# Steps 3 and 4 of an eight-core attention kernel: exponentials, output halves and value projections in another order

## The chip, the cores and the metric

The kernel runs on the 8 cores of one Trainium2 chip. Each core does the same work on its own eighth of the batch (8 graphs of 128 nodes with 384 features), and no core talks to another. The metric is the time of one execution on the device in microseconds (us), which is the time of the slowest core. Each core has a TensorE for matrix products (PE in the rows, PEld for its weight loads), a VectorE (DVE), a ScalarE (ACT), a GpSimd (POOL) and a SyncE (SP), which here only issues transfers. Each engine works through its own list of instructions in order; the lists meet in semaphores.

## The reference

Two graph transformer layers follow each other, each inside a residual connection and a layer norm. All inputs are float32.

```python
x = layernorm(x + L0(x, adj))     # 12 heads of 32, softmax(q k^T * 384**-0.5 + adj), a projection Wo, bo
x = layernorm(x + L1(x, adj))     # 8 heads of 48, q, k, v with biases, softmax(... + adj), wo, bo
# inside L1:
#   x = rmsnorm(x + attn_out, alpha1, gamma1)
#   x = rmsnorm(x + silu(x @ w1 + b1) @ w2 + b2, alpha2, gamma2)   # 384 -> 1536 -> 384
```

In L0 a row of scores that is zero everywhere gives zero attention weights; that is why the largest absolute score of each row is taken (`largest`, L884).

## The kernel before

**Precision.** Every matrix product on the long path is made of three: each float32 operand is split into a high half (rounded to the format of TensorE) and a low half (the rest), and high*high, high*low and low*high are summed in PSUM (`PARTS`). So each projected or attended tile needs two evacuations: ScalarE copies the high half, and VectorE subtracts it from the PSUM bank to get the low half. The value tiles `v` are not split; VectorE adds the bias and writes them once (`evacuate`, L846 for layer 0, L848 and L850 for layer 1).

**Steps.** The attention part runs 16 steps: steps 0 to 7 are layer 0, one graph each (12 heads, three PSUM banks of transposed weights), steps 8 to 15 are layer 1 (8 heads, two banks). Projections are made for groups of four graphs, four groups in all (phases 0 to 3), and are spread over the steps. X, K, Q and V in the lists stand for the transposed input, the keys, the queries and the values; V(1,2) is the value tile of the third graph of phase 1, first used in step 6. Four lists by step say where a projection stands: `EARLY`, `MIDDLE`, `BEFORE`, `AFTER`. The same lists are walked by TensorE (which makes the product), ScalarE (high halves) and VectorE (low halves and value tiles).

**TensorE in step n** (L609 to L629): `EARLY[n]`; the scores of step n+1 (`score`, L496), which need all of `copy_pT(n)` of the step before; `MIDDLE[n]`; the output product of step n-1 (`output`, L539), which waits for the low half of the attended tile (`o_low_done`); `BEFORE[n]`; the transposes of the normalised weights (`turn_probs`, L509), bank by bank, each waiting for GpSimd's `probs_ready` and for VectorE's `s_read` of step n+1; `AFTER[n]`; the attention product (`attend`, L523 and L529), which waits bank by bank for ScalarE's copies. TensorE may only write a projection's bank when VectorE has evacuated an earlier one (`free_bank`), and a key projection of a phase waits for all three low halves of that phase's X.

**ScalarE in step n** (L757 to L801): the first exponentials of step n+1, `EXPS_FIRST[n]` twelfths of its heads (8, in step 1: 4); high halves of `MIDDLE` and `BEFORE`; the copies of the transposed weights to SBUF (`copy_pT`, L698), which the attention product reads; the remaining exponentials; high halves of `AFTER`; the high half of the attended tile (`high_o`, L705), which waits for `attend(n)`; and the high half of a weight matrix that has been loaded (`high_w`, L658), in step 4 that of Q1. Before its first exponential in step 4 it also scales a bias column (L771).

**VectorE in step n** (L990 to L1021): low halves of `EARLY`; scores plus adjacency with the row maximum (`add_adjacency`, L875, 12 or 8 instructions); residual and moments of step n-1 (L909 to L922, in layer 1 L916 and L917); `MIDDLE`; the low half of a weight matrix; `BEFORE`; in layer 0 `largest(n+1)`; `weigh(n+1)`, the reciprocals of the row sums (L892 and in layer 0 L896), which waits for the last exponential of step n+1; `AFTER`; and the low half of the attended tile (`low_o`, L901), which waits for `high_o`.

**GpSimd in step n**: `finish(n-1)`, the end of the norm (L1108 to L1122); `normalise(n+1)` (L1095), which multiplies the exponentials by the weights, bank by bank, and waits for `weigh(n+1)`; `add_bo(n+1)` (L1088). The X transposes of phase 2 in step 5 wait for `finish(3)`.

After step 15 come the gated feed-forward products (L573, L593) and the stores. The orders are written out by hand; no planner changes them.

Of the kernel before, what the change touches and what calls it, by code (L numbers as in the profile page):

```python
# [28 lines left out]
STEPS = 2 * N  # L29
# [18 lines left out]
EARLY, MIDDLE, BEFORE, AFTER = ({s: [] for s in range(STEPS)} for _ in range(4))  # L48
# [5 lines left out]
        EARLY[s0], BEFORE[s0], AFTER[s0] = [("X", ph, c) for c in range(DC)], [("K", ph, 0), ("K", ph, 1)], [("K", ph, 2)]  # L54
    MIDDLE[s0 + 1], BEFORE[s0 + 1] = [("Q", ph, 0)], [("Q", ph, 1), ("Q", ph, 2)]

for slots, ph in (((AFTER[1], MIDDLE[3], BEFORE[4], AFTER[4]), 1), ((MIDDLE[7], AFTER[7], BEFORE[8], AFTER[8]), 2),
                  ((AFTER[10], AFTER[11], MIDDLE[12], AFTER[12]), 3)):
    for g in range(G):
        slots[g].append(("V", ph, g))  # L60
# [11 lines left out]
HELD = 5  # L72
WARM_UP = 14

EXPS_FIRST = [4 if n == 1 else 8 for n in range(STEPS)]

GATE = [[5, 0, 6, 1, 7, 2, 8, 3, 9, 4, 10, 11], list(range(FC))]
GATE_NO = [{m: t * FC + k for k, m in enumerate(GATE[t])} for t in range(GROUPS)]
# [3 lines left out]
def at_least(eng, sem, value):  # L82

    if value > 0:
        eng.wait_ge(sem, value)
# [17 lines left out]
def build(nc, x, x_turned, adj_in, q0, k0, v0, bv0, o0, bo0, q1, bq1, k1, bk1, v1, bv1, o1, bo1,  # L103
# [6 lines left out]
    def of(n):  # L110
        return layers[n // N]
# [5 lines left out]
    with ExitStack() as ctx:  # L117
# [533 lines left out]
        def _(act):  # L651
# [49 lines left out]
            def high_o(n):  # L701
                act.wait_ge(pv_ready, n + 1)

                at_least(act, op_ready, n)
                act.activation(oT[:, HIGH, :, :].rearrange("p c k -> p (c k)"), o_bank[:, 0:D],  # L705
                               ACT.Copy).then_inc(o_high_done, 1)
# [50 lines left out]
            for n in range(STEPS):  # L757
                done = 0

                def exps(twelfths):  # L760
                    nonlocal done
                    if n + 1 < STEPS:
                        upto = of(n + 1).heads * twelfths // 12
                        for h in range(done, upto):
                            exp(n + 1, h)
                        done = upto

                if n == G:

                    act.wait_ge(vectors_loaded[1], 16 * 7)  # L770
                    act.activation(bqs_c[:, :], bq_c[:, :], ACT.Copy, scale=layer1.scale).then_inc(bias_scaled, 1)  # L771
                    act.wait_ge(bias_scaled, 1)
                for use in EARLY[n]:
                    high(*use)
                exps(EXPS_FIRST[n])
                for use in MIDDLE[n]:
                    if use[0] != "V":
                        high(*use)
                for m in HELD_EARLY.get(n, []):
                    hold(m)  # L780
                for use in BEFORE[n]:
                    if use[0] != "V":
                        high(*use)
                for m in HELD_BEFORE.get(n, []):
                    hold(m)
                for q in range(of(n).nb):
                    copy_pT(n, q)
                if n == TURN_STEP:
                    for c in range(DC):
                        high_h(0, c)  # L790
                exps(12)
                for use in AFTER[n]:
                    if use[0] != "V":
                        high(*use)
                for m in HELD_AFTER.get(n, []):
                    hold(m)
                high_o(n)
                for m in HELD_LATE.get(n, []):
                    hold(m)
                for name in SPLIT_AT.get(n, []):  # L800
                    high_w(name)  # L801
# [18 lines left out]
        def _(dve):  # L820
# [15 lines left out]
            def evacuate(kind, ph, i):  # L836
                u = USE_NO[(kind, ph, i)]
                src = j_at(u)
                L = layers[ph // GROUPS]
                if kind == "V":  # L840
                    dve.wait_ge(j_ready, u + 1)
                    if ph == GROUPS:

                        dve.memset(v_tail[i][:, :, 16:48], 0.0).then_inc(v_padded, 1)
                    if L is layer0:
                        op = dve.tensor_tensor(v[:, i, 0:D], src[:, 0:D], L.bv[:, :], ALU.add)  # L846
                    else:
                        dve.tensor_tensor(v[:, i, 0:2 * P], src[:, 0:2 * P], L.bv[:, 0:2 * P], ALU.add)  # L848
                        for a in range(2):
                            op = dve.tensor_tensor(v_tail[i][:, :, a * 48:a * 48 + 16],  # L850
                                                   src[:, 2 * P:D].rearrange("p (j a d) -> p j a d", a=2, d=16)[:, :, a, :],
                                                   L.bv[:, 2 * P:D].rearrange("p (j a d) -> p j a d", a=2, d=16)[:, :, a, :], ALU.add)
                else:
                    dve.wait_ge(high_done, HIGH_NO[(kind, ph, i)] + 1)
                    hi = rows_of(kind, ph, HIGH, i).bitcast(F32)
                    if kind == "X" or L is layer0:
                        op = dve.tensor_tensor(rows_of(kind, ph, LOW, i), src, hi, ALU.subtract)
                    else:
                        op = dve.scalar_tensor_tensor(out=rows_of(kind, ph, LOW, i), in0=src, in1=hi, op0=ALU.add, op1=ALU.subtract,
                                                      scalar=(bqs_c if kind == "Q" else bk_c)[:, i:i + 1])  # L860
                op.then_inc(j_done, 1)
# [19 lines left out]
            def largest(n):  # L881

                dve.wait_ge(s_read, SB * (n + 1))
                dve.tensor_reduce(row_abs[:, n % 2, :], scores[:, :, :], AX.X, ALU.max,  # L884
                                  apply_absolute_value=True).then_inc(abs_done, 1)
# [104 lines left out]
            for n in range(STEPS):  # L990
                more = n + 1 < STEPS
                if n == G:

                    dve.wait_ge(vectors_loaded[1], 16 * 7)
                    dve.wait_ge(bias_scaled, 1)
                for use in EARLY[n]:
                    evacuate(*use)
                if more:
                    add_adjacency(n + 1)
                if n == 0:  # L1000
                    low_w("O0")
                if n > 0:
                    residual(n - 1)
                if n > 0:
                    moments(n - 1)
                for use in MIDDLE[n]:
                    evacuate(*use)
                for name in SPLIT_AT.get(n - 1, []):
                    low_w(name)
                if n == TURN_STEP:  # L1010
                    for c in range(DC):
                        low_h(0, c)
                for use in BEFORE[n]:
                    evacuate(*use)
                if more and n + 1 < N:
                    largest(n + 1)
                if more:
                    weigh(n + 1)
                for use in AFTER[n]:
                    evacuate(*use)  # L1020
                low_o(n)  # L1021


            dve.wait_ge(s_ready, SB * STEPS)
# [206 lines left out]
```

## Time and profile before

| what | value |
|---|---|
| median of 3 runs | 298.14 us |
| the three runs | 283.01, 298.14, 298.16 us |
| the profiled execution | 283.09 us |
| its span (slowest core, core 5) | 281.1 us |
| spans of the 8 cores | 280.2, 279.9, 280.3, 279.4, 280.0, 281.1, 280.5, 277.9 us |
| their mean granted clocks | 0.988, 0.987, 0.988, 0.992, 0.992, 0.988, 0.987, 0.994 |
| busy on core 5: TensorE, weight loads | 267.3 us (95%), 234.7 us (83%) |
| VectorE, ScalarE, GpSimd | 191.4 us (68%), 164.9 us (59%), 141.4 us (50%) |
| TensorE waited for VectorE's low half in `output` (L539) | 1.0 us, once |
| TensorE waited for ScalarE's copy in `attend` (L523) | 0.7 us, once |

The profile is one execution. The span runs from the first to the last instruction of a core, and 2.0 us of the execution's own time lie outside the span of its slowest core. A busy share says how much of the span an engine worked; the idle time in front of an instruction, with the engine that ended it, says what that engine was waiting for. The granted clock is the share of full speed that TensorE was given.

### The profile page before, as it was taken

To read this page: it belongs to the slowest core of one execution; us is meant where nothing else is said; L and a number is where in the kernel's file an instruction comes from. 1 tells how busy PE (TensorE), PEld (TensorE's weight loads), DVE (VectorE), ACT (ScalarE), POOL (GpSimd) and SP (SyncE) were. 2 spreads that over 40 slices of the span, in tenths; PEclk is the share of its full clock that TensorE was granted. 3 is DMA by queue.
4 is the path that set the end of the run, shared out by engine and by line. 5 is a ranking of instruction groups with operands and counts; after the bars stand their busy time and mean duration, and the time that the engine had idled before them with its cause. 6 is when DMAs were issued, how large, how long until landed. Compare 5 with 4: busy or idle time off the path is not lost.

```text
span 281.1 us, 6469 instructions; the slowest of 8 cores (277.9 to 281.1 us)
## 1 busy us (share of the span) xinstructions
PE 267.3 (95%) x2254; PEld 234.7 (83%) x2254; DVE 191.4 (68%) x621; ACT 164.9 (59%) x490; POOL 141.4 (50%) x174
## 2 busy tenths in 40 slices
PE   5999999997999999999999999999999999999990
PEld 4789778886888898888889888887899988899990
DVE  1668987988698779755787963459756646225764
ACT  2557879787979697667487776387400257630000
POOL 1005555757646768738467868319921257002331
PEclk9799999999999999999999999999999999999997
DMA  6997830030003125500203203131302011000001
GB/s 146 259 322 192 194 88 30 2 114 33 0 2 113 33 85 153 157 0 3 84 2 87 87 0 86 44 99 52 117 32 79 3 58 57 0 2 1 28 33 54
DMA packets 16960, 20.62 MB, mean 73 GB/s; under 512 B 3360, under 2 KB 16160, under 8 KB 16928
## 3 DMA queue, kind: packets, MB, share of 16 engines
q1 hardware_dynamic: 16928, 20.20, 25.0%
q8 instruction: 19, 0.31, 0.5%
q14 instruction: 13, 0.11, 0.1%
HBM read 17.05 MB, written 3.15 MB: 72 GB/s over the span
## 4 chain that ended last, share of the span: by engine, by line
PE 64%; DVE 6%; POOL 2%; ACT 2%; issue 2%; POOLq 0%; ACTq 0%; DVEq 0%
PE bank L593 17%; PE bank L573 13%; PE bank L452 9%; PE bank L539 7%; PE bank L449 5%; PE bank L496 4%; PE bank L509 3%; PE bank L523 2%; DVE gT L936 2%; DVE xb L917 1%; PE bank L437 1%; PE bank L529 1%; DVE gT L932 1%; PE bank L550 1%; POOL probs L1095 1%
## 5 line engine op out<-in xcount | busy, mean ns | idle before, releaser
L686 ACT ACTIVATE probs<-scores,neg_max 128x128 f32<-128x128 f32 x160 | 62.2, 395 | 13.7 <-DVE neg_max L875 12.2
L1095 POOL TENSOR_TENSOR probs<-probs,weight 128x512 f32<-128x512 f32 x40 | 40.6, 1040 | 28.2 <-DVE weight L896 22.9
L573 PE MATMUL bank<-xT,w_slot 128*128 128x512 f32 x216 | 51.2, 393 | 0.0
L573 PEld LDWEIGHTS bank<-xT,w_slot 128*128 128x128 f32 x216 | 40.0, 188 | 8.9 <-issue 0.9
L875 DVE CUSTOM_DVE_ANT_0 scores<-bank,adj 128x128 f32<-128x128 f32 x160 | 35.1, 286 | 3.7 <-PE bank L496 3.6
L686 ACT ACTIVATION_READ_ACCUMULATOR probs<-scores,neg_max 128x1 f32 x160 | 30.8, 193 | 0.0
L936 DVE TENSOR_TENSOR gT<-bank,gT 128x512 fp32r<-128x512 f32 x24 | 16.1, 688 | 17.0 <-ACT gT L737 16.9
L452 PE MATMUL bank<-xT,w_slot 128*128 128x512 f32 x108 | 26.4, 395 | 0.0
L1139 POOL TENSOR_TENSOR z_scalars<-z_scalars,minus_half 128x1 f32<-128x1 f32 x8 | 6.4, 799 | 35.1 <-DVE z_scalars L951 35.1
L698 ACT ACTIVATE pT<-bank 128x512 f32<-128x512 f32 x40 | 21.1, 592 | 4.1 <-PE bank L509 4.1
L452 PEld LDWEIGHTS bank<-xT,w_slot 128*128 128x128 f32 x108 | 19.9, 188 | 4.1
L449 PE MATMUL bank<-w_slot,xT 128*128 128x384 f32 x108 | 21.2, 343 | 0.0
L509 PE MATMUL bank<-ident,probs 128*128 128x128 f32 x160 | 20.4, 273 | 0.4 <-POOL probs L1095 0.4
L593 PE MATMUL bank<-w_slot,gT 128*128 128x384 f32 x108 | 20.3, 335 | 0.0
L496 PEld LDWEIGHTS bank<-gT 32*128 32x128 f32 x576 | 17.4, 186 | 3.4 <-issue 3.1
L496 PE MATMUL bank<-gT 32*128 32x128 f32 (+1 forms) x576 | 20.2, 280 | 0.0
L509 PEld LDWEIGHTS bank<-ident,probs 128*128 128x128 f32 x160 | 18.4, 140 | 2.0 <-DVE neg_max L875 0.4
L732 ACT ACTIVATE bank<-bank,b_c 128x512 f32<-128x512 f32 x19 | 12.5, 657 | 12.3 <-PE bank L573 12.3
L593 PEld LDWEIGHTS bank<-w_slot,gT 128*128 128x128 f32 x108 | 19.0, 188 | 0.2
L449 PEld LDWEIGHTS bank<-w_slot,xT 128*128 128x128 f32 x108 | 18.5, 188 | 0.4
L593 PE MATMUL bank<-w_o,gT 128*128 128x384 f32 x96 | 18.2, 335 | 0.4 <-DVE gT L936 0.4
L593 PEld LDWEIGHTS bank<-w_o,gT 128*128 128x128 f32 x96 | 16.7, 188 | 0.7 <-DVE gT L936 0.7
(113 smaller groups left out, 527.0 us busy)
## 6 DMA issues: line engine op xcount, KB each, us to landing
stage<-in_L_gnn_w_dram SPq DMA_DIRECT2D x8, 576.0 KB, 5.2
x_nat<-in_x_dram SPq DMA_DIRECT2D x2, 768.0 KB, 9.9
x<-x_nat SPq DMA_DIRECT2D x8, 192.0 KB, 4.6
v<-x SPq DMA_DIRECT2D x8, 192.0 KB, 2.6
out_dram<-xb SPq DMA_DIRECT2D x8, 192.0 KB, 1.9
probs<-in_x_turned_dram SPq DMA_DIRECT2D x3, 256.0 KB, 6.3
pT<-in_x_turned_dram SPq DMA_DIRECT2D x1, 768.0 KB, 11.0
stage<-in_L_gnn_Wk_dram SPq DMA_DIRECT2D x3, 192.0 KB, 6.3
```

Of the source, the lines that this page charges most:

```text
L449: mm = pe.matmul(dst[:, 0:D], x_T[ph][:, a, c, i * P:(i + 1) * P], w[:, b, c, :], start=k == 0, stop=k == len(todo) - 1)
L452: mm = pe.matmul(dst, w[:, a, c, i * P:(i + 1) * P], x_T[ph][:, b, c, :], start=k == 0, stop=k == len(todo) - 1)
L496: mm = pe.matmul(out_, query_rows(a, c)[rows, keys], moving, start=c == 0 and part == 0, stop=c == DC - 1 and part == 2, skip_group_check= ...
L509: mm = pe.transpose(s_bank[:, q, j * P:(j + 1) * P], probs[:, n % 2, q * HB + j, :], ident[:, :])
L539: mm = pe.matmul(o_bank[:, 0:D], oT[:, a, c, :], w_o[n // N][:, b, c, :], start=k == 0, stop=k == len(todo) - 1)
L573: mm = pe.matmul(f_banks[F_AT[k]], w[:, a, c, (m % PIECE) * P:(m % PIECE + 1) * P], xT[:, b, c, :], start=i == 0, stop=i == len(todo) - 1)
L593: mm = pe.matmul(s_bank[:, n % 3, 0:D], gT[:, m, a, g * P:(g + 1) * P], place[:, b, at, :], start=m == order[0] and i == 0, stop=m == orde ...
L686: op = act.activation(probs[:, n % 2, h, :], scores[:, h, :], ACT.Exp, scale=-1.0, bias=neg_max[:, n % 2, h:h + 1], accum_out=row_sum[:, n ...
L698: act.activation(pT[:, q * HB:(q + 1) * HB, :].rearrange("p h k -> p (h k)"), s_bank[:, q, :], ACT.Copy).then_inc(pT_ready, 1)
L875: op = dve.tensor_tensor_reduce(out=scores[:, h, :], in0=s_bank[:, j, c * P:(c + 1) * P], in1=adj[:, n % N, :], scale=-1.0, scalar=HIGHEST ...
L936: dve.tensor_tensor(gT[:, m, LOW, :], gate_bank(t, m), gT[:, m, HIGH, :].bitcast(F32), ALU.subtract).then_inc(g_low, 1)
L1095: pool.tensor_tensor(probs[:, n % 2, hs, :], probs[:, n % 2, hs, :], weight[:, n % 2, hs].unsqueeze(2).to_broadcast([P, HB, P]), ALU.mult) ...
```

## The change

Three orders are altered.

- Step 3 on ScalarE: six exponentials of step 4 instead of eight ahead of the copies, then two more, then the high half of the attended tile, then the last four. On VectorE the low half of the attended tile of step 3 comes ahead of the reciprocals of step 4.
- Step 4 on TensorE: V(1,2) is projected between the scores of step 5 and the output product of step 3 instead of behind that product. On VectorE the order of this tile does not change, as nothing stands between its two places.
- All steps with a value tile in `AFTER` (1, 4, 7, 8, 10, 11, 12): VectorE evacuates the tile ahead of the reciprocals instead of behind them.

In every step but 3 the second call of `exps(12)` has nothing left to do. The numbers of the projections in the order of use, and so their PSUM banks, are the same.

```diff
-for slots, ph in (((AFTER[1], MIDDLE[3], BEFORE[4], AFTER[4]), 1), ((MIDDLE[7], AFTER[7], BEFORE[8], AFTER[8]), 2),
+for slots, ph in (((AFTER[1], MIDDLE[3], MIDDLE[4], AFTER[4]), 1), ((MIDDLE[7], AFTER[7], BEFORE[8], AFTER[8]), 2),
...
-EXPS_FIRST = [4 if n == 1 else 8 for n in range(STEPS)]
+EXPS_FIRST = [4 if n == 1 else 6 if n == 3 else 8 for n in range(STEPS)]
+EXPS_THEN = [8 if n == 3 else 12 for n in range(STEPS)]
...
-                exps(12)
+                exps(EXPS_THEN[n])
                 for use in AFTER[n]:
                     if use[0] != "V":
                         high(*use)
                 for m in HELD_AFTER.get(n, []):
                     hold(m)
                 high_o(n)
+                exps(12)
...
                 if more and n + 1 < N:
                     largest(n + 1)
+                for use in AFTER[n]:
+                    if use[0] == "V":
+                        evacuate(*use)
+                if EXPS_THEN[n] < 12:
+                    low_o(n)
                 if more:
                     weigh(n + 1)
                 for use in AFTER[n]:
-                    evacuate(*use)
-                low_o(n)
+                    if use[0] != "V":
+                        evacuate(*use)
+                if EXPS_THEN[n] == 12:
+                    low_o(n)
```

## Rows read from the trace of the kernel before

**Rows 1.** Windows of core 5, steps 5 to 12: length, busy time (instructions) per engine, PEclk, DMA.

```profile
79.00:152.00 73.00, 72.76 (x770) 63.16 (x769) 55.54 (x226) 54.84 (x183) 47.54 (x56) 1.00 0.24 69
```

**Rows 2.** Timeline, PE of core 5, steps 3 to 5: start, length, engine, line, what [idle before].

```profile
63.83 1.29 PE L523 MATMUL bank<-pT,v 128*32 128x128 f32 x24 [0.69 <-ACT pT L698]
65.06 1.22 PE L496 MATMUL bank<-gT 32*128 32x128 f32 x36
67.30 1.81 PE L539 MATMUL bank<-w_slot,oT 128*128 128x384 f32 x9 [1.02 <-DVE oT L901]
68.95 1.72 PE L449 MATMUL bank<-w_slot,w_o 128*128 128x384 f32 x9
70.51 1.47 PE L509 MATMUL bank<-ident,probs 128*128 128x128 f32 x12
...
74.30 1.73 PE L437 MATMUL bank<-ident,x_nat 128*128 128x128 f32 x12
...
78.79 4.29 PE L452 MATMUL bank<-xT,w_slot 128*128 128x512 f32 x18
```

**Rows 3.** Timeline, ACT of core 5, steps 3 and 4.

```profile
60.01 0.40 ACT L686 ACTIVATE probs<-scores,neg_max 128x128 f32<-128x128 f32 x1 [1.25 <-DVE neg_max L875]
...
63.12 1.53 ACT L698 ACTIVATE pT<-bank 128x512 f32<-128x512 f32 x3
...
66.09 0.48 ACT L705 ACTIVATE oT<-bank 128x384 fp32r<-128x384 f32 x1
...
68.15 0.40 ACT L686 ACTIVATE probs<-scores,neg_max 128x128 f32<-128x128 f32 x1 [1.49 <-issue]
...
74.43 0.49 ACT L705 ACTIVATE oT<-bank 128x384 fp32r<-128x384 f32 x1
```

**Rows 4.** Timeline, DVE of core 5, steps 3 to 5.

```profile
63.60 1.74 DVE L884 TENSOR_REDUCE row_abs<-scores 128x12 f32<-128x1536 f32 x1
...
66.60 0.56 DVE L901 TENSOR_TENSOR oT<-bank,oT 128x384 fp32r<-128x384 f32 x1
67.07 0.28 DVE L875 CUSTOM_DVE_ANT_0 scores<-bank,adj 128x128 f32<-128x128 f32 x1
...
76.50 1.89 DVE L857 TENSOR_TENSOR xT<-bank,xT 128x512 fp32r<-128x512 f32 x3 [0.77 <-ACT xT L670]
```

**Rows 5.** Timeline, POOL of core 5, steps 3 and 4.

```profile
66.74 3.04 POOL L1095 TENSOR_TENSOR probs<-probs,weight 128x512 f32<-128x512 f32 x3 [1.41 <-DVE weight L896]
...
72.40 0.66 POOL L1114 TENSOR_SCALAR x_nat<-y,scalars 128x384 f32<-128x384 f32 x1
```

**Rows 6.** Windows of core 0, from 64 to 72 us: columns as in Rows 1.

```profile
64.00:72.00 8.00, 7.17 (x37) 7.16 (x38) 6.68 (x31) 5.12 (x23) 5.73 (x8) 0.79 0.05 18
```

**Rows 7.** Timeline, PE of core 0, step 4.

```profile
64.83 2.98 PE L539 MATMUL bank<-w_slot,oT 128*128 128x384 f32 x9 [1.02 <-DVE oT L901]
```

**Rows 8.** Spans and mean granted clock by core.

```profile
core 6: 280.5 us, clock 0.987
```

**Rows 9.** Timeline, DVE of core 5, steps 12 and 13.

```profile
155.31 0.37 DVE L848 TENSOR_TENSOR v<-bank,bv_b 128x256 f32<-128x256 f32 x1
...
155.86 0.55 DVE L901 TENSOR_TENSOR oT<-bank,oT 128x384 fp32r<-128x384 f32 x1
...
158.99 1.21 DVE L916 TENSOR_TENSOR x_nat<-y,alpha_b 128x384 f32<-128x384 f32 x1
```

**Rows 10.** Timeline, POOL of core 5, steps 10, 12 and 13.

```profile
140.29 2.04 POOL L1095 TENSOR_TENSOR probs<-probs,weight 128x512 f32<-128x512 f32 x2 [2.14 <-DVE weight L892]
...
156.78 2.04 POOL L1095 TENSOR_TENSOR probs<-probs,weight 128x512 f32<-128x512 f32 x2
158.78 1.00 POOL L1088 TENSOR_TENSOR xb<-x_nat,bo_b 128x384 f32<-128x384 f32 x1
```

**Rows 11.** Timeline, PE of core 5, steps 11 and 13.

```profile
143.57 1.03 PE L509 MATMUL bank<-ident,probs 128*128 128x128 f32 x8
...
158.96 0.63 PE L509 MATMUL bank<-ident,probs 128*128 128x128 f32 x4 [0.17 <-POOL probs L1095]
```

## The prediction

> **What bounds the kernel now.** I read the busy shares first, then what TensorE waited for, then the timelines of the four engines around steps 3 to 5, and last the same stretch on the other cores. TensorE is busy for 95% of the span, and from step 5 to step 12 for 72.76 of 73.00 us [rows 1]. So a kernel as this one gains only where TensorE stands still, and what another engine saves elsewhere is worth nothing. In the middle of the kernel two gaps stand out, and the change aims at both. In step 3 `attend` waits 0.69 us for the first copy, and the copies then pace it (1.29 us, where the scores that follow it start at 65.06). In step 4 the output product of step 3 waits 1.02 us for the low half [rows 2]. Beyond these, hardly anything is idle until step 13. The chain of waits runs back from that output product over `low_o`, the reciprocals and the last four exponentials of step 4, which stand ahead of `high_o` [rows 3, 4].
>
> **Step 3, ScalarE.** Eight exponentials run from 60.01 to 63.12, 0.389 us each [rows 3]. With six, the copies start at 62.34 and end at 63.77 instead of 64.55 (1.43 us for three, to where the next instruction stands). Their banks are there: TensorE was free at 63.83 - 0.69 = 63.14, when the last transpose was done, and the third copy starts after that. `attend` can start at 63.14, stays paced by the copies, and ends 0.78 us earlier, at 64.28 instead of 65.06 [rows 2]. Two more exponentials go until 64.54, `high_o` has its tile by then, and its result is there at 65.02 (0.48 us) [rows 3]. On VectorE `largest(4)` holds the engine until 65.34, so `low_o` runs from 65.34 to 65.90 (0.56 us) instead of ending at 67.16 [rows 4]. The price: the last four exponentials start 0.37 us later, so the reciprocals do, and GpSimd gets its weights at 67.1 instead of 66.74 [rows 5].
>
> **Step 4, TensorE.** The scores of step 5 run from 64.28 to 65.50 (1.22 us), V(1,2) to 67.06 (68.95 to 70.51, 1.56 us) [rows 2]. The low half is there since 65.90, so the gap of 1.02 us is gone, and the output product ends at 68.7 (1.65 us). Even without V(1,2) in front, it would have waited only 0.4 us. What is late next is `normalise(4)`: it takes 3.04 us [rows 5], ends at 70.14, and TensorE, at `turn_probs(4)` from 68.7, waits some 0.5 us for its third bank and is through at 70.65. Before, it was through at 70.51 + 1.47 = 71.98 [rows 2], 1.3 us later. The exponentials of step 5 don't move: VectorE starts the additions of step 5 at 67.02 after the reciprocals, before at 67.07 [rows 4], and so the copies of step 4 stay where they are, from 71.25 (eight exponentials behind 68.15) [rows 3]. They pace `attend(4)`, and the X transposes start near 73.2 instead of 74.30 [rows 2]: 1.1 us of gain. `finish(3)` ends at 73.06 and slips to 73.15 at most behind the later `normalise(4)` [rows 5], so it just holds them or doesn't.
>
> **Step 5.** Here part of the gain is given back. The key projections need the three low halves of X. These ended at 76.50 + 1.89 = 78.39, 0.40 us ahead of the key projections at 78.79 [rows 2, 4]. Ahead of the X halves ScalarE has the exponentials of step 5 (through at 71.25 + 1.43 + 4 x 0.385 = 74.22, unmoved), `high_o(4)` and a weight half. Only `high_o(4)` moves, from 74.43 to 74.22, as its tile comes earlier [rows 3]. So the low halves end at 78.2, TensorE waits there for 0.5 us, and of 1.1 us **0.6 us** are left (78.79 to 78.2). Behind that place TensorE has no slack to give back [rows 1], so 0.6 us reach the end. Between 0 and 1.7 us (both gaps whole) I take 0.6, as the X halves are the nearest row. One unknown lies in it: the first exponential of step 5 starts at 68.15 although its three scores are there at about 67.8, and the profile names no engine for it [rows 3]. If the new order frees it, the gain is 0.9; if its delay doubles, 0.2.
>
> **V(1,3) and the other tiles.** A value tile is three instructions in layer 1, 0.55 us (155.31 to 155.86) [rows 9], and now stands ahead of the reciprocals. In layer 0 (steps 1 and 4) VectorE was idle before the reciprocals anyway, and I cost it at nothing. In steps 7, 8, 10, 11 and 12 the weights come up to 0.55 us later, in steps 7 and 8, where the padding is cleared as well, by somewhat more. What hides it is GpSimd's and TensorE's distance. In step 10 the weights are multiplied by 142.33 and TensorE turns them at 143.57, 1.24 us later. In step 12 GpSimd takes its weights at 156.78 directly behind the norm of the step before, 0.9 us after VectorE has them ready under the old order (before 155.31), leaving it 0.3 us or more [rows 9, 10, 11]. Cost 0. If the cover were gone, step 12 would pay one for one, since TensorE already waits 0.17 us for that product [rows 11]. No transfer is moved, and SyncE's list only sees V(1,3) done earlier.
>
> **The port.** In step 13 a VectorE multiplication with both inputs in SBUF took 1.21 us while GpSimd added (158.78 to 159.78); a value tile's first addition, with one input in PSUM, took 0.37 us beside GpSimd's norm [rows 9, 10]. The Trainium skill, "SBUF — State Buffer", section "SBUF: two separate sides", says that VectorE (with two SBUF inputs or in a two-port mode) and GpSimd take one port pair for a whole instruction. By that rule the moved reciprocal of step 12, were it in such a mode, would wait for GpSimd's running instruction until 156.8 and the sum would be 0.3 us of gain instead of 0.6; the rows show neither for a reciprocal.
>
> **Sum.** 283.09 - 0.6 = 282.5 us for an execution like the profiled one (span 281.1, and 2.0 us around it). That is the level of the lowest run shown, 283.01. The median of the three, 298.14, lies 15.05 us above the profiled one, and the trace holds nothing of that distance. The change has nothing in it that would remove or bring it; a new set of runs can lie at 282.5 or at 297.5.
>
> **The rivals.**
> - **The whole gap comes through**, 1.3 us or more: 281.4 (281.0 to 281.9). It needs the X halves to come earlier. For it: the unexplained start at 68.15, and core 0, which in this stretch shows a granted clock of 0.79, between the levels of 1.2 and 2.4 GHz, and nine output products in 2.98 us against core 5's 1.81, behind the same gap of 1.02 us [rows 2, 6, 7]. Cores 1, 2 and 6 look the same. If the gap goes, so should that drop, and those cores gain 1.2 us more. Against it: core 5, which sets the span, has no such drop, and core 6 has 280.5 [rows 8], so their gain stays below the slowest core. The Trainium skill, "TensorE: Matmul & The Clock Gate", section "What's actually happening", calls the slow clock the default that activity lifts; by it alone the four cores gain, and the time is that of core 5. Chance 0.17.
> - **Nothing comes through**: X halves or weights later than worked out take the 0.6 us. 283.1 (282.9 to 283.3). For it: only 0.2 us of the gain at step 5 rests on a moved instruction, the rest on 0.4 us of slack. Also here: the change does nothing, as the output product is ready anyway. Chance 0.20.
> - **A clock drop moves to the slowest core**: slower. TensorE keeps two waits of 0.5 us within 10 us, at `turn_probs(4)` and ahead of the keys. Four of eight cores dropped behind 1.02 us, core 5 didn't. If it drops now, its next nine products cost 2.98 - 1.81 = 1.17 us more [rows 2, 7], and the ones behind them some of it again: 282.5 + 1.2 to 1.8 = 283.7 to 284.3. It decides from a loss above 0.6. Against it: both waits are shorter than the old one. Chance 0.08.
> - **Late weights in steps 10 to 13**: 0.3 us less by the port, or all of the gain: 282.8 to 283.3. Chance 0.05.
>
> **Chances.** The forecast (282.2 to 282.8) has 0.50. Its own range with the neighbouring cases is 281.0 to 284.0. As the median of a new set can lie 15.05 us higher, the range must take that level in as well: up to 283.5 + 15.05 = 298.55, so 281.0 to 298.6. What a measurement of this kernel can tell from no change is about 2%, 5.7 us; compared at one level, no case reaches it. 0.95 for within 2%, 0.02 for faster and 0.03 for slower, for what no row shows.
>
> **What would show it.** Right: no wait of `output` in step 4; V(1,2) directly behind the scores; `attend(3)` 0.8 us shorter from the last transpose to its end; a wait for GpSimd's product in `turn_probs(4)` and one for VectorE's low halves ahead of the keys of step 5; from there all instructions 0.6 us earlier; and no core with a lowered clock in step 4. Wrong: the X halves ending earlier than 78.2 on core 5, TensorE waiting for weights in steps 9 to 13, or a drop of the clock behind the new waits.

## The result and the profile after

The changed kernel takes 282.18 us (median of 14 runs, 280.63 to 297.81), the kernel before 298.15 us (median of 14, 282.62 to 299.61). In some executions, of every kernel here, two or more cores are granted a clock of 0.81 for the whole attention part and the time is some 15 us longer; comparisons hold one level against the same level, and the 16 us between the two medians say nothing of the change. At one level the ratio is 0.9955, 95% interval 0.9933 to 0.9976: of 283 us this is **1.27 us less (0.7 to 1.9)**, faster by more than the noise and far below 2%. The prediction had said 282.5 us for an execution like the profiled one, 0.6 us less than before. The time lies in the range of the prediction; the gain is twice the one forecast. The profiled execution of the changed kernel took 281.78 us, its slowest core 279.8 us (277.6 to 279.8; before, 277.9 to 281.1).

The timeline of TensorE in the changed kernel (core 6, the slowest; start, length, engine, line, what, and in brackets the idle time before it). Against [rows 2]:

```profile
62.15 1.29 PE L524 MATMUL bank<-pT,v 128*32 128x128 f32 x24
63.36 1.22 PE L497 MATMUL bank<-gT 32*128 32x128 f32 x36
64.52 1.83 PE L450 MATMUL bank<-w_slot,w_o 128*128 128x384 f32 x9
66.19 1.72 PE L540 MATMUL bank<-w_slot,oT 128*128 128x384 f32 x9
67.75 1.25 PE L510 MATMUL bank<-ident,probs 128*128 128x128 f32 x8
69.37 0.63 PE L510 MATMUL bank<-ident,probs 128*128 128x128 f32 x4 [0.37 <-POOL probs L1104]
...
71.52 0.86 PE L524 MATMUL bank<-pT,v 128*32 128x128 f32 x24
72.33 1.53 PE L438 MATMUL bank<-ident,x_nat 128*128 128x128 f32 x12
73.79 1.23 PE L497 MATMUL bank<-gT 32*128 32x128 f32 x36
74.95 1.84 PE L540 MATMUL bank<-w_slot,oT 128*128 128x384 f32 x9
77.32 4.38 PE L453 MATMUL bank<-xT,w_slot 128*128 128x512 f32 x18 [0.53 <-DVE xT L859]
```

Both gaps are gone: neither the attention product (62.15) nor the output product (66.19) has an idle time in front. In their place stand two others: 0.37 us for GpSimd's third bank (69.37) and 0.53 us for VectorE's halves of X ahead of the keys (77.32). The other engines in the same stretch, ScalarE, VectorE and GpSimd in this order, against [rows 3, 4, 5]:

```profile
61.42 1.54 ACT L699 ACTIVATE pT<-bank 128x512 f32<-128x512 f32 x3
...
63.62 0.48 ACT L706 ACTIVATE oT<-bank 128x384 fp32r<-128x384 f32 x1
...
67.26 0.41 ACT L687 ACTIVATE probs<-scores,neg_max 128x128 f32<-128x128 f32 x1 [1.53 <-issue]
...
73.33 0.48 ACT L706 ACTIVATE oT<-bank 128x384 fp32r<-128x384 f32 x1
```

```profile
62.67 1.74 DVE L886 TENSOR_REDUCE row_abs<-scores 128x12 f32<-128x1536 f32 x1
64.33 0.55 DVE L903 TENSOR_TENSOR oT<-bank,oT 128x384 fp32r<-128x384 f32 x1
65.67 0.23 DVE L894 RECIPROCAL inv_sum<-row_sum 128x12 f32<-128x12 f32 x1 [0.79 <-ACT probs L687]
...
72.10 0.55 DVE L848 TENSOR_TENSOR v<-bank,bv_b 128x384 f32<-128x384 f32 x1
73.47 0.23 DVE L894 RECIPROCAL inv_sum<-row_sum 128x12 f32<-128x12 f32 x1 [0.82 <-ACT probs L687]
...
75.38 1.89 DVE L859 TENSOR_TENSOR xT<-bank,xT 128x512 fp32r<-128x512 f32 x3 [0.98 <-ACT xT L671]
```

```profile
66.19 3.04 POOL L1104 TENSOR_TENSOR probs<-probs,weight 128x512 f32<-128x512 f32 x3 [1.77 <-DVE weight L898]
```

The high half stands at 63.62 between the exponentials, and the low half at 64.33 directly behind `largest`, ahead of the reciprocals at 65.67. V(1,3) is evacuated at 72.10, 1.37 us ahead of the reciprocals at 73.47, which wait for ScalarE. The X halves end at 75.38 + 1.89 = 77.27, and the keys start at 77.32.

I measure the schedule by one yardstick, on each core by itself: **from the start of the scores of step 4 to the start of the third key product of step 5**. In the changed kernel it is 82.77 - 56.35 = 26.42 us on core 6 and 26.40 to 26.44 us on all eight. In the kernel before, it was 26.86 to 26.89 us on cores 3, 4, 5 and 7, and 28.32 to 28.38 us on cores 0, 1, 2 and 6, the ones with the lowered clock [rows 6, 7]. So the schedule gives back 0.46 us on every core, and on half of them 1.48 us more. At the start of the keys of step 5 it is still 0.54 us (20.97 us behind the scores of step 4 on core 6, 21.51 on core 5 of [rows 2], where those scores start at 57.28); from there to the third key product the changed kernel takes 5.45 us instead of 5.35. Behind the yardstick nothing differs:

```profile
64.00:72.00 8.00, 7.61 (x83) 6.79 (x78) 7.03 (x33) 6.47 (x30) 5.85 (x9) 1.00 0.09 29
80.00:152.00 72.00, 71.76 (x769) 62.61 (x768) 54.63 (x210) 53.88 (x176) 47.52 (x56) 1.00 0.23 70
152.00:165.00 13.00, 12.70 (x185) 10.68 (x184) 10.49 (x43) 9.52 (x32) 11.26 (x12) 1.00 0.15 47
```

These are windows of core 6 of the changed kernel (length, busy time and instructions of TensorE, weight loads, VectorE, ScalarE, GpSimd; then granted clock, DMA). From 80 to 152 us TensorE stands still for 0.24 us, as in [rows 1], and in step 13 it waits 0.17 us for the weights, as in [rows 11].

### The profile page after: what moved, and what is told of

Its sections match the earlier page's. It is cut to its first block, busy times and chain, and to the rows that moved or that the text cites. A ratio compares the mean times of both kernels' runs of the same rounds, so it can differ in the third digit from the quotient of the medians.

```text
span 279.8 us, 6469 instructions; the slowest of 8 cores (277.6 to 279.8 us)
## 1 busy us (share of the span) xinstructions
PE 267.8 (96%) x2254; PEld 234.6 (84%) x2254; DVE 191.6 (68%) x621; ACT 164.8 (59%) x490; POOL 141.5 (51%) x174
## 4 chain that ended last, share of the span: by engine, by line
PE 60%; DVE 6%; ACT 4%; issue 3%; POOL 2%; POOLq 0%; ACTq 0%; DVEq 0%
PE bank L594 17%; PE bank L574 13%; PE bank L453 9%; PE bank L540 5%; PE bank L450 4%; PE bank L497 3%; PE bank L510 3%; PE bank L524 2%; DVE gT L938 2%; ACT probs L687 2%; DVE xb L919 1%; PE bank L530 1%; DVE gT L934 1%; PE bank L551 1%; ACT pT L699 1%
```

## The experiments

Two questions were open: which of the three parts brings the 0.46 us, and how much of the time is the lowered clock. Beside the yardstick, a second measure: every execution lists span and mean granted clock of its eight cores. I take the mean span of all cores whose mean clock is above 0.98, over all runs of a kernel. The error given is the standard error. A mean clock of 0.988 or less is my mark for a core with a drop; it is rough, as core 5 of the first profile had 0.988 from a drop at another place, at the start of the kernel.

| kernel | yardstick, full clock (us) | yardstick at 0.81 (us) | mean span, full clock (us, cores) |
|---|---|---|---|
| before (three chips) | 26.88, with a drop 28.35 | not profiled | 279.91 +- 0.11 (58), 280.18 +- 0.16 (38), 280.30 +- 0.17 (30) |
| changed | 26.41 | 28.44 | 278.64 +- 0.09 (98), 279.20 +- 0.31 (12) |
| V(1,2) alone | 26.88, with a drop 28.41 | 28.44 | 279.32 +- 0.11 (58), 279.95 +- 0.25 (14) |
| step 3 alone | not profiled | 29.07 | 279.82 +- 0.23 (16), 280.23 +- 0.22 (10) |
| value tiles alone | not profiled | 29.24, with a drop 30.55 | 280.5 +- 0.22 (8) |
| V(1,2) and value tiles | 26.37 | 28.44 | 278.9 +- 0.55 (6) |
| before, gaps filled | 26.88, no drop | 30.12 | 279.14 +- 0.15 (40), 279.59 +- 0.20 (32) |
| changed, Q1 later | 25.63 | 28.44 | 277.88 +- 0.16 (34), 278.53 +- 0.38 (10) |
| changed, Q1 later, exponentials first | 25.57 | not profiled | 277.60 +- 0.14 (36) |

### V(1,2) alone

```diff
-for slots, ph in (((AFTER[1], MIDDLE[3], BEFORE[4], AFTER[4]), 1), ...
+for slots, ph in (((AFTER[1], MIDDLE[3], MIDDLE[4], AFTER[4]), 1), ...
```

> The kernel before with one edit: V(1,2) is projected ahead of the output product of step 3. Yardstick on every core: time from the start of the scores of step 4 to the start of the third key product of step 5; before 26.9 us on cores without a lowered clock and 28.4 us on cores with one, after 26.4 us on all. Theory A (two parts: 0.5 us by schedule, held down by the X halves of step 5, and a clock drop that goes with the gap): V(1,2) alone fills the wait of 1.02 us, yardstick 26.4 us on all cores, no lowered clock in step 4, TensorE waiting some 0.4 us ahead of the keys, fast level 1.0 to 1.5 us below before. Theory B (the gain comes from step 3 on ScalarE): yardstick 26.9 us where the clock is full, and the fast level at most 0.3 us below before.

In its first profile all cores have the clock of 0.81, and TensorE waits for nothing in this stretch. On another chip, again:

> The kernel before with V(1,2) ahead of the output product of step 3 and nothing else, on another chip. At a clock of 0.81 it had the same yardstick as the changed kernel with Q1 later (28.44 us) and no wait. At the full clock theory A expects 26.4 us on all cores and the time of the changed kernel within 0.2 us; theory B (the order on ScalarE in step 3 brings the gain) 26.9 us.

Measured at the full clock: 26.87 to 26.89 us, not 26.4. Theory A misses; theory B has the number, but not the reason, as the experiments below show that the order of step 3 is not what brings the gain either. TensorE on core 4, then VectorE on the same core:

```profile
64.97 1.72 PE L539 MATMUL bank<-w_slot,oT 128*128 128x384 f32 x9
...
70.32 1.09 PE L437 MATMUL bank<-ident,x_nat 128*128 128x128 f32 x8
72.50 0.63 PE L437 MATMUL bank<-ident,x_nat 128*128 128x128 f32 x4 [1.08 <-DVE v L846]
```

```profile
71.45 0.23 DVE L892 RECIPROCAL inv_sum<-row_sum 128x12 f32<-128x12 f32 x1 [1.25 <-ACT probs L686]
...
71.80 0.55 DVE L846 TENSOR_TENSOR v<-bank,bv_b 128x384 f32<-128x384 f32 x1
```

The output product at 64.97 no longer waits, so V(1,2) does fill the gap. But the X transposes of step 5 stop after eight of twelve for 1.08 us, for VectorE's line 846. That is the evacuation of V(1,3) at 71.80, behind the reciprocals at 71.45: the third X tile goes into the bank of V(1,3) (`free_bank`). Behind this wait the clock drops as well, on one of the six cores at full clock (core 5; the nine products took 1.83 to 1.85 us on the other five), in its timeline and its window:

```profile
72.79 0.63 PE L437 MATMUL bank<-ident,x_nat 128*128 128x128 f32 x4 [1.08 <-DVE v L846]
...
74.50 2.84 PE L539 MATMUL bank<-w_slot,oT 128*128 128x384 f32 x9
```

```profile
64.00:72.00 8.00, 7.71 (x71) 6.96 (x69) 6.66 (x32) 6.51 (x30) 5.72 (x8) 1.00 0.03 10
72.00:80.00 8.00, 7.21 (x59) 6.46 (x60) 7.38 (x34) 5.77 (x21) 4.56 (x5) 0.79 0.01 2
```

By time this kernel gains all the same: the mean span at the full clock is 0.59 us (+- 0.16) below before on the same chip, with an unchanged yardstick. The mark of a drop is on 12 of 58 cores instead of 30 of 58, and (0.52 - 0.21) x 1.48 us is 0.46 us of it.

### Step 3 alone

`EXPS_FIRST`, `EXPS_THEN`, the second `exps(12)` and the earlier `low_o` as in the change; V(1,2) in `BEFORE[4]`, and this in VectorE's step:

```diff
-                for use in AFTER[n]:
-                    if use[0] == "V":
-                        evacuate(*use)
                 if EXPS_THEN[n] < 12:
                     low_o(n)
                 if more:
                     weigh(n + 1)
                 for use in AFTER[n]:
-                    if use[0] != "V":
-                        evacuate(*use)
+                    evacuate(*use)
```

> The kernel before with the order of step 3 alone (six exponentials, copies, two, high half, four; low half ahead of the reciprocals), V(1,2) and the value tiles as before. Theory A: the output product waits 0.3 to 0.5 us, too little for a lowered clock; the X halves hold the rest, so the yardstick is again 26.4 us, and the fast level 1.0 to 1.5 us below before. Theory C (parts add up: the value projection brings its own share): yardstick 26.6 us or more and a gain clearly smaller than that of the full change.

> The kernel before with the order of step 3 alone, on another chip; at a clock of 0.81 it kept a wait of 0.37 us at the X transposes for V(1,3), yardstick 29.07 against 28.44 us. At the full clock: the output product waits 0.3 to 0.5 us, the X transposes wait 0.9 to 1.1 us for V(1,3)'s bank, yardstick 26.88 us on most cores, no gain but for the cores whose clock drops less often; mean span at full clock between 279.2 and 279.9 us. My first expectation for this kernel, 26.4 us, left the bank out.

Ratios to before 0.9978 (0.9960 to 0.9997) and 0.9997 (0.9958 to 1.0037). In both profiles all cores have the clock of 0.81, where the kernel keeps a wait the changed one has not (second profile, core 4):

```profile
69.28 2.03 PE L540 MATMUL bank<-w_slot,oT 128*128 128x384 f32 x9
...
78.93 0.72 PE L438 MATMUL bank<-ident,x_nat 128*128 128x128 f32 x4 [0.37 <-DVE v L848]
```

The output product has no wait, the X transposes wait 0.37 us for V(1,3); yardstick 29.07 us against 28.44. The expectation of 26.88 us at the full clock was not seen in a trace; the spans at the full clock lie 0.36 us (16 cores) and 0.07 us (10 cores) below before on the same chip, with errors of 0.3 us: a gain that can't be told from none. The first ratio lies just clear of 1, the second does not.

### Value tiles alone

The same edit of VectorE's step as in the change, with `EXPS_FIRST`, the exponentials and V(1,2) as before.

> The kernel before with its value tiles evacuated ahead of the reciprocals and nothing else. At the full clock: the output product of step 3 still waits 1.02 us, about half of the cores show a lowered clock behind it, yardstick (scores of step 4 to third key product of step 5) 26.9 and 28.4 us, mean span of the cores at full clock as before (279.9 us). In steps 7 to 12 TensorE waits no longer for weights. Rival: the earlier banks alone bring 0.4 us, yardstick 26.4.

Ratio 0.9978 (0.9944 to 1.0011), no difference that can be told. Its profile shows the clock of 0.81 on all cores. The gap is there, and behind it a drop on three of eight cores; core 7, then core 2:

```profile
70.74 2.03 PE L540 MATMUL bank<-w_slot,oT 128*128 128x384 f32 x9 [0.76 <-DVE oT L903]
```

```profile
69.26 2.80 PE L540 MATMUL bank<-w_slot,oT 128*128 128x384 f32 x9 [0.76 <-DVE oT L903]
```

The same nine products take 2.03 us on the one and 2.80 us on the other behind the same wait of 0.76 us. Step 3 alone, at the same clock, has neither this wait nor a drop on any of 16 cores: there its order by itself closes the gap of step 4. The full-clock part of the expectation was not profiled.

### V(1,2) and the value tiles, without step 3

```diff
-EXPS_FIRST = [4 if n == 1 else 6 if n == 3 else 8 for n in range(STEPS)]
-EXPS_THEN = [8 if n == 3 else 12 for n in range(STEPS)]
+EXPS_FIRST = [4 if n == 1 else 8 for n in range(STEPS)]
+EXPS_THEN = [12 for n in range(STEPS)]
```

> The changed kernel with step 3 on ScalarE as before (eight exponentials, copies, four, high half; reciprocals ahead of the low half): only V(1,2) ahead of the output product and the value tiles ahead of the reciprocals. V(1,2) alone moved the wait to the X transposes of step 5, 1.08 us behind V(1,3)'s evacuation, yardstick 26.88. If the order of the tiles is what lets the gain through: no wait at the X transposes, yardstick 26.4 us, held by the X halves, no clock drop, mean span at full clock 278.6 us like the changed kernel. Rival (the order of step 3 is needed too): 26.7 us or more.

As expected: 26.36 to 26.38 us on the four cores at full clock, 28.44 us on the others, and no drop. TensorE on core 2:

```profile
63.27 1.29 PE L524 MATMUL bank<-pT,v 128*32 128x128 f32 x24 [0.69 <-ACT pT L699]
...
67.32 1.72 PE L540 MATMUL bank<-w_slot,oT 128*128 128x384 f32 x9
...
72.67 1.53 PE L438 MATMUL bank<-ident,x_nat 128*128 128x128 f32 x12
...
77.65 4.36 PE L453 MATMUL bank<-xT,w_slot 128*128 128x512 f32 x18 [0.52 <-DVE xT L859]
```

The wait of `attend` (0.69 us) is back, and it costs nothing: the X halves hold the keys 0.52 us anyway. So **these two parts together are the whole gain of the schedule**; the order of step 3 adds none at the full clock. The changed kernel has 26.38 and 26.39 us on the same chip (its second profile, below), which is the same. With six full-clock spans, its time alone would settle nothing; the yardstick does.

### The gaps filled

```diff
+            def keep_busy(count):
+
+                u = USE_NO[("V", 1, 2)]
+                free_bank(u)
+                for _ in range(count):
+                    pe.transpose(j_at(u)[:, 0:P], ident[:, :], ident[:, :])
...
+                if n == 4:
+                    keep_busy(9)
                 if n > 0:
                     output(n - 1)
...
+                if n == 3:
+                    keep_busy(6)
                 attend(n)
```

> The kernel before in its own order, with 15 transposes of the identity into the unused bank of V(1,2) added: 6 ahead of the attention product of step 3 and 9 ahead of the output product of step 3. They compute nothing that is used; TensorE is busy through both gaps and waits as long as before. Theory A: no core shows a lowered clock in step 4, the yardstick is 26.9 to 27.0 us on all cores instead of 26.9 or 28.4, and the fast level falls by what the clock alone is worth, 0.5 to 0.9 us. Rival (the drop has nothing to do with the gap): four cores or so still show 0.79 in that stretch and the time is that of before or later.

> The kernel before in its own order, with 15 transposes of the identity (not used by anything) in its two gaps, on another chip; its first traces had four cores with the full clock and four with 0.81 throughout, and the four with the full clock showed no drop in step 4. Theory A: at the full clock the time falls by 0.5 to 0.9 us against the kernel before, although no wait of the schedule is shorter (yardstick, scores of step 4 to third key product of step 5: 26.9 us on every core). Rival: the ratio is 1.000, the clock drops of other cores do not matter for the slowest.

In the first profile four cores have the full clock, a yardstick of 26.89 us and no drop. On the second chip all eight cores had the full clock. Timeline and window of core 3:

```profile
61.95 0.82 PE L538 MATMUL bank<-ident 128*128 128x128 f32 x6
62.80 1.29 PE L523 MATMUL bank<-pT,v 128*32 128x128 f32 x24
...
65.18 1.20 PE L538 MATMUL bank<-ident 128*128 128x128 f32 x9
66.27 1.83 PE L546 MATMUL bank<-w_slot,oT 128*128 128x384 f32 x9
```

```profile
64.00:72.00 8.00, 8.00 (x86) 7.78 (x83) 7.02 (x33) 6.51 (x29) 6.01 (x9) 1.00 0.09 29
```

The transposes (line 538) take the place of the idle time, the products start when they did before, and the clock is 1.00. The yardstick is 26.87 to 26.89 us on all eight cores; at the full clock no core of any execution shows a mean clock of 0.988 or less, as 52% of the cores of the kernel before do on this chip. Their mean span falls from 279.91 to 279.14 us, **0.77 us (+- 0.19)**, with not one wait of the schedule shortened. That is 0.52 x 1.48 us = 0.77 us. The rival, that the other cores' drops do not matter, falls for the mean. For the slowest core it is open: the executions with all cores at full clock are too few (282.12 and 282.38 us against 282.53 and 282.62), and the slowest core of a group of four (0 to 3 or 4 to 7, all at full clock) falls from 280.74 +- 0.08 (10 groups) to 280.33 +- 0.29 us (8 groups), by 0.4 +- 0.3 us. With V(1,2) alone it is 280.22 +- 0.13 us (12 groups), 0.5 +- 0.15 us below before at the same yardstick.

At 0.81 filling brings nothing: the yardstick is 30.12 us without a wait, against 29.24 us of the value tiles alone, which have the gap of step 4 and no drop; the kernel before was not profiled at this clock. The ratio of the times is 1.0009 (0.9986 to 1.0033).

### Q1 later

```diff
                 for use in EARLY[n]:
                     high(*use)
+                if n == 5:
+                    for name in SPLIT_AT[4]:
+                        high_w(name)
                 exps(EXPS_FIRST[n])
...
-                for name in SPLIT_AT.get(n, []):
+                for name in SPLIT_AT.get(n, []) if n != 4 else []:
                     high_w(name)
```

> The changed kernel with the high half of weight matrix Q1 on ScalarE moved from the end of step 4 to behind the three X halves of step 5 (1.17 us of ScalarE work). Theory A: the X halves end 1.1 us earlier, the wait ahead of the keys of step 5 (0.53 us) is gone, yardstick 25.8 to 25.9 us, fast level 0.4 to 0.6 us below the changed kernel. Rival (something else holds the keys, the banks or the attended tile): the wait stays, named after another engine, and the time is that of the changed kernel.

> The changed kernel with the high half of Q1 behind the X halves, on another chip; at a granted clock of 0.81 TensorE waited for nothing in steps 3 to 5. At the full clock theory A expects the wait ahead of the keys of step 5 (0.53 us) gone, the yardstick at 25.8 to 25.9 us instead of 26.4, and a time 0.5 us below that of the changed kernel, 1.5 to 1.9 us below before. Rival: another engine's wait takes its place, 26.4 us.

TensorE, then VectorE, core 4 at the full clock:

```profile
67.45 0.63 PE L510 MATMUL bank<-ident,probs 128*128 128x128 f32 x4 [0.37 <-POOL probs L1107]
...
73.02 1.84 PE L540 MATMUL bank<-w_slot,oT 128*128 128x384 f32 x9
74.70 4.29 PE L453 MATMUL bank<-xT,w_slot 128*128 128x512 f32 x18
```

```profile
72.40 1.89 DVE L862 TENSOR_TENSOR xT<-bank,xT 128x512 fp32r<-128x512 f32 x3
```

The X halves end at 74.29, and the keys follow the output product without a wait. The yardstick is 25.62 to 25.65 us, 0.78 us less than in the changed kernel and 0.2 us better than expected. The wait of 0.53 us cost more than its length, as the rows of two products overlap by some 0.16 us where none waits: now the keys start 1.68 us after the output product does, where they started 2.37 us after it (0.69 us), and the third key product follows 5.35 us after the first instead of 5.45. The mean span at the full clock is 277.88 us, 2.0 us below before on the same chip, where 1.5 to 1.9 was expected; the two executions with all cores at full clock took 281.65 and 281.74 us, 0.9 us less than the two of before; on the first chip the ratio was 0.9958 (0.9938 to 0.9978). At 0.81 TensorE waited for nothing in this stretch in either kernel, both have 28.44 us.

### Q1 later and the exponentials first

As above, and in step 3 the high half behind all exponentials again:

```diff
-EXPS_THEN = [8 if n == 3 else 12 for n in range(STEPS)]
+EXPS_THEN = [12 for n in range(STEPS)]
```

> As the kernel with Q1 later, but in step 3 the last four exponentials stay ahead of the high half of the attended tile (six, copies, six, high half); V(1,2) alone has to cover the later low half. Theory A: the output product waits 0.1 us or nothing, the wait of 0.37 us for GpSimd's third bank in step 4 is gone since the weights come 0.37 us earlier, and the attention product of step 4 gives half of it back to the copies: yardstick 25.6 to 25.7 us, 0.2 us below the kernel with Q1 later. Rival: the low half is late again and the output product waits 0.3 us or more; no gain.

TensorE on core 4:

```profile
65.23 1.80 PE L540 MATMUL bank<-w_slot,oT 128*128 128x384 f32 x9
66.87 1.62 PE L510 MATMUL bank<-ident,probs 128*128 128x128 f32 x12
...
69.99 1.21 PE L524 MATMUL bank<-pT,v 128*32 128x128 f32 x24
...
75.42 4.29 PE L453 MATMUL bank<-xT,w_slot 128*128 128x512 f32 x18
```

No wait in the whole stretch. The third bank's 0.37 us is gone, but the attention product is paced by the copies again (1.21 us against 0.86 at 71.52 in the changed kernel). The yardstick is 25.55 to 25.59 us, 0.06 us less than with Q1 later alone, where 0.2 was expected. Mean span 277.60 us, and its two executions with all cores at the full clock took 281.52 and 281.08 us, against 282.53 and 282.62 of before beside them, 1.3 us less. By the mean of the cores it is the fastest of these kernels, 2.3 us (+- 0.2) below before.

### The changed kernel again

> The changed kernel again, beside its parts on one chip: yardstick 26.41 us on every core at full clock, mean span of those cores 278.6 us, 1.2 to 1.3 us below before; 0.46 us of it by the schedule and 1.48 us times the share of cores whose clock drops before (0.52).

The ratio is 0.9974 (0.9938 to 1.0009), alone not decisive. The two cores at full clock in its profile have 26.38 and 26.39 us, with waits of 0.37 and 0.51 to 0.53 us. The twelve spans, 279.2 +- 0.3 us, lie above the 278.6 expected and 1.1 us below the 280.3 of before on this chip.

## Why the prediction was right or wrong

- **Both gaps filled by the step**: right. The last transpose of step 3 and the attention product follow each other, V(1,2) and the output product stand directly behind the scores.
- **A wait for GpSimd's third bank**: right in kind, 0.37 us where 0.5 was worked out. The weights came 0.3 to 0.4 us later, as said.
- **The keys held by the X halves**: right, 0.53 us against 0.5. At the start of the keys the gain is 0.54 us, where 0.6 was forecast; 0.1 us of it is lost behind the wait, before the third key product, so that 0.46 us are left. That Q1's half is what stands ahead of X on ScalarE is shown by moving it.
- **"In layer 0 I cost it at nothing"**: the step that failed on the side of the schedule. V(1,3)'s evacuation behind the reciprocals is not idle cover but the bank of the third X tile. In the kernel before, [rows 2] show the X transposes from 74.30 for 1.73 us, where the changed kernel has 1.53, a hint that I left unread. With TensorE 1.1 us earlier it becomes a wait of 1.08 us, and takes everything V(1,2) brings to the schedule. The sum came out nearly right as both edits are in the change; read part by part it was wrong: the first part of the prediction, the order of step 3, which I worked out at 0.78 us in `attend`, brings nothing at the keys, and the tile that I priced at zero decides.
- **"Their gain stays below the slowest core"**: the step that failed in the size, and the one that made the forecast half of what was measured. I had seen the lowered clock on four cores [rows 6, 7] and set it aside, since core 5 of that one execution was the slowest without it in step 4 [rows 8]. Core 5 was late for another reason. Its first products had to wait 1.99 us for VectorE, and its clock fell there, to 0.79 in the mean of the stretch from 8 to 16 us, which it did on no other core of that profile (timeline and window of core 5, before):

```profile
6.75 14.14 PE L461 MATMUL bank<-xT,w_slot 128*128 128x512 f32 x54 [1.99 <-DVE w_slot L974]
```

```profile
8.00:16.00 8.00, 8.00 (x30) 6.43 (x29) 3.70 (x7) 3.76 (x7) 0.00 (x0) 0.79 0.95 265
```

  In another execution another core is late, and in the 58 full-clock cores beside the filled kernel 52% have the mark of a drop. Taking it away is worth 0.77 us in the mean of the cores. With the schedule's 0.46 this is 1.23 us, and 279.91 - 278.64 = 1.27 us was measured in the mean spans, though on different chips; the ratio says 1.27 us. The slowest core, which is what the metric counts, may pay less of it. In ten groups of four at full clock it has the mark in three, where 52% of all cores have it, and the two kernels with fewer drops and the same yardstick make the slowest of four 0.4 +- 0.3 (gaps filled) and 0.5 +- 0.15 us (V(1,2) alone) faster. So the term that I put at nothing is an estimated 0.5 us for the slowest core of four, and 0.46 + 0.5 us lies within the 0.7 to 1.9 us of the ratio; the share for the slowest of all eight is not shown. The price of a drop was too small as well, 1.17 us for the nine products where the yardstick shows 1.48.
- **The rule on the clock**: the Trainium skill, "TensorE: Matmul & The Clock Gate", section "What's actually happening", calls the slow clock the default that activity lifts. The traces agree: behind 1.02 us of waiting nine products took 2.98 us on core 0, and with that time filled by transposes that nothing uses no core dropped; behind the same wait four other cores kept the full clock. I used the rule for the four cores and gave the result a chance of 0.17, in place of putting it into the sum.
- **The port**: nothing was seen of it. TensorE's wait for the weights in step 13 stayed 0.17 us, so late weights cost nothing in steps 7 to 13. A reciprocal did not wait for GpSimd either. In the kernel before, that of step 12 ran within an instruction of GpSimd, from 154.13 to 155.72 (VectorE, then GpSimd, core 5):

```profile
155.19 0.20 DVE L892 RECIPROCAL weight<-row_sum 128x8 f32<-128x8 f32 x1
```

```profile
154.13 1.59 POOL L1120 TENSOR_SCALAR x_nat<-x_nat,scalars 128x384 f32<-128x384 f32 x1
```

  In the changed kernel it took 0.20 us as well, directly behind the value tile (154.45 on core 6). So it does not behave as the variant of the sum with 0.3 us assumed. A reading in the prediction is off here: [rows 9, 10] leave the weights 1.47 us of cover under the old order (155.31 to 156.78), and 0.9 us is what remains of it under the new one.
- **A drop on the slowest core** behind the two new waits: by the mean clock not on any of 98 full-clock cores of the changed kernel (0.37 and 0.53 us, 8 us apart), but on 12 of 58 in the kernel with V(1,2) alone, behind 1.08 us.

What stays open: how step 3 alone and the value tiles alone behave at the full clock, in a trace; the share of drops in the kernel before differs between chips (0.52, 0.29 and 0.27 of the full-clock cores), and with it what the change brings; and what the drops are worth on the slowest of all eight cores.

## What to carry to other kernels

On an engine that never stands still, price each edit at the next place where a buffer or a half is late, not at the gap: a product pulled forward gains only if the evacuation that frees its bank moves with it. Look at all cores of a profile before you call a loss hidden: the slowest core of one trace may be late for a reason of its own, and in the next execution the slowest may be one that has the loss. How much of it reaches the slowest core has to be measured; here it was 0.77 us in the mean of the cores and an estimated 0.5 us for the slowest of four. And a gap in TensorE can cost more than its length; filling it with work of no use shows how much of it is the clock.

## What the runs showed of the hardware

A wait of 1.02 us, with one of 0.69 us some 2.5 us ahead of it, let the granted clock fall to 0.79, in the mean of the stretch from 64 to 72 us, on some cores and not on others, in the same execution and at the same place of the program; that cost 1.48 us, more than the wait itself. The wait of 0.69 us without the other did not do it on any of the four full-clock cores of the kernel with V(1,2) and the value tiles. Which cores get the drop is not explained. Two waits of 0.37 and 0.53 us, 8 us apart, did not do it on any core. It happens at the lower level as well: behind 0.76 us of waiting, 3 of 8 cores granted 0.81 took 2.71 to 2.80 instead of 2.03 us for nine products. A wait costs more than its length even where the clock stays full: 0.53 us ahead of the keys cost 0.78 us at the third key product. That the start of the exponentials of step 5 comes some 0.4 us after its scores is the same in every kernel (an idle time of 1.49 to 1.53 us with no engine named, behind the scaling of the bias); no run tells why.
